# A graph network's first sums: constant matmuls in TensorE's waits, and tile 5 of x turned behind group 2

## The edit

TensorE gets extra matmuls of a constant table (iota2, 128 rows by 256 columns, bf16) by its own first 128 columns, into the PSUM bank of tile 0 of x, which ScalarE has copied out by then and nobody reads again. Four stand behind the transpose of the first half of the keys, seven behind the second, two behind group 0, four behind group 1 and four behind group 3. Ahead of the key transposes TensorE also waits for the table and for the copy of tile 0. Tile 5 of x is transposed behind group 2 rather than group 3, and ScalarE copies it at the same place in its own order.

```diff
         turn_at = {6: half + 2, 7: half + 3, 12: half + 4}
         high_at = {5: half, 8: half + 1, 9: half + 2, 10: half + 3, 11: half + 4}
         low_at = {7: half, 10: half + 1, 11: half + 2, 12: half + 3, 13: half + 4}
+        early_cols = {EARLY - 3: half, EARLY - 1: half + 1}
         w1_at = {CHG[1] + t: t for t in range(HT)}
         assert EARLY == half and NT == half + 5 and max(cols_at) < CHG[1] and CHG[1] + HT <= NG and 2 + DT <= x_bank(half)
 
@@ -574,8 +575,8 @@
                 x_turn(k)
             for g in range(EARLY):
                 group_out(g)
-                if g >= EARLY - 2:
-                    x_turn(half + g - (EARLY - 2))
+                if g in early_cols:
+                    x_turn(early_cols[g])
             act.wait_ge(flag_set, 1)
             bad = act.value_load(flag[0:1, 0:1], min_val=0, max_val=1)
             with act.If(bad == 0):
@@ -1151,9 +1152,18 @@
             for k in range(half):
                 x_cols(k)
             pe.wait_ge(start_set, 2)
+            flat = iota2[:, :, :].rearrange("p a b -> p (a b)")
+
+            def between(n):
+                for _ in range(n):
+                    mm(ps[:, x_bank(0), 0:2 * P], flat[:, 0:P], flat, start=True, stop=True)
+
+            pe.wait_ge(const, 6)
+            pe.wait_ge(xT_set, 1)
             for c in range(2):
                 pe.wait_ge(rel_set, c + 1)
                 nc.tensor.transpose(ps[:, c, 0:NW], rel[0:NW, c * RUN:(c + 1) * RUN], ident[0:NW, 0:NW]).then_inc(rel_T, 1)
+                between((4, 7)[c])
 
             def count():
                 pe.wait_ge(n_out_set, 2)
@@ -1199,8 +1209,10 @@
                 build(g)
                 if g == 0:
                     count()
-                if g >= EARLY - 2:
-                    x_cols(half + g - (EARLY - 2))
+                if g in early_cols:
+                    x_cols(early_cols[g])
+                elif g < EARLY - 1:
+                    between((2, 4, 4, 4)[g])
             pe.wait_ge(flag_set, 1)
             bad = pe.value_load(flag[0:1, 0:1], min_val=0, max_val=1)
             with pe.If(bad == 0):
```

## What the kernel has to compute

```python
edge_index = jnp.stack([src, dst])
# layer 0
src, dst = edge_index
agg = jax.ops.segment_sum(x[src], dst, num_segments=N)
h = (1.0 + eps) * x + agg
h = jax.nn.relu(batch_norm(h @ W1 + b1, g1, be1))
h = jax.nn.relu(batch_norm(h @ W2 + b2, g2, be2))
x = layernorm(x + x + h)
# layer 1
h = jax.nn.relu(x @ W1b + b1b) @ W2b + b2b
out = layernorm(x + h + jax.ops.segment_sum(h[col], row, num_segments=N))
```

## The kernel as it stood

| what | us |
|---|---|
| median of 3 runs | 254.96 |
| the profiled execution, its time / its span | 255.28 / 253.1 |
| TensorE busy in the span | 231.9 (92%) |
| TensorE's waits for the keys ahead of their two transposes | 1.06 and 1.37 |
| TensorE's wait for the one-hots of groups 0, 1, 2, 3 | 1.93, 0.64, 0.46, 0.47 |
| matmuls of group 5 / first matmul of the sums, start | 24.69 / 25.14 |
| one sum matmul of 250 columns, start to start, at 25.5 / at 27.4 | 0.21 / 0.12 |
| granted TensorE clock at 14 to 16 / 17 to 26 / 27 to 34 | 1.00 / 0.50 / 1.00 |
| VectorE idle between 26.5 and 32.1: for ScalarE, TensorE, TensorE, ScalarE | 0.40, 0.30, 0.56, 0.20 |

### Its profile

The page is one execution under the profiler, slowest core; times in us unless marked ns, Lnnn a source line. Parts: engine busy times, 40 slices in busy tenths (PEclk is TensorE's granted clock), DMA queues, the critical chain, the costliest instruction groups (busy, mean ns, idle before and its releaser), DMA issues.

```text
span 253.1 us, 3841 instructions
## 1 busy us (share of the span) xinstructions
PE 231.9 (92%) x1433; PEld 199.4 (79%) x1433; DVE 159.3 (63%) x369; ACT 134.0 (53%) x226; POOL 84.5 (33%) x75
## 2 busy tenths in 40 slices
PE   0837999999999999999999999999999699999991
PEld 0826998777888888888888888888889698888970
DVE  1769799873966343455555237361789989685374
ACT  0726674654867067454555406353735537935473
POOL 5510000003920006565655400404096449501241
PEclk9975999999999999999999999999999889999998
DMA  4378600000066501111000195505049900000334
GB/s 107 143 228 223 165 3 0 4 0 5 0 261 245 181 0 44 41 41 41 3 0 0 29 213 104 104 3 104 1 78 162 209 0 0 3 0 0 128 123 157
DMA packets 32323, 19.96 MB, mean 79 GB/s; under 512 B 21928, under 2 KB 27085, under 8 KB 32303
## 3 DMA queue, kind: packets, MB, share of 16 engines
q1 hardware_dynamic: 31796, 19.45, 29.2%
q0 software_dynamic: 160, 0.13, 0.2%
q10 hardware_dynamic: 346, 0.10, 0.2%
HBM read 8.51 MB, written 5.92 MB: 57 GB/s over the span
## 4 chain that ended last, share of the span: by engine, by line
PE 66%; DVE 14%; DMA 7%; ACT 7%; issue 2%; SPq 1%; POOL 1%; DVEq 0%
PE ps L1249 22%; PE ps L1193 17%; PE ps L1312 9%; PE ps L1330 6%; PE ps L1266 5%; PE ps L1279 4%; DMA plane_T<-planes 3%; DVE xT L964 2%; DVE hot_s L817 2%; PE ps L1173 2%; ACT xr L678 2%; DMA src_i<-in_src 2%; DMA pairs<-pair 2%; ACT planes L669 1%; DVE small_t L919 1%
## 5 line engine op out<-in xcount | busy, mean ns | idle before, releaser
L919 DVE BATCH_NORM_STATS2 small_t<-ps 128x6 f32<-128x500 f32 (+1 forms) x36 | 21.6, 600 | 41.4 <-PE ps L1249 25.2
L1193 PE MATMUL ps<-AT,xh 128*128 128x500 f32 (+2 forms) x120 | 43.2, 370 | 0.0
L1193 PE MATMUL ps<-AT,xl 128*128 128x500 f32 (+2 forms) x120 | 41.4, 355 | 0.0
L1249 PE MATMUL ps<-h0h,wh 128*128 128x500 f32 (+1 forms) x96 | 33.9, 353 | 0.0
L1249 PE MATMUL ps<-h0h,wl 128*128 128x500 f32 (+1 forms) x96 | 33.9, 353 | 0.0
L1249 PE MATMUL ps<-h0l,wh 128*128 128x500 f32 (+1 forms) x96 | 33.8, 352 | 0.0
L470 POOL TENSOR_TENSOR wl<-w1s,wh 128x512 fp32r<-128x512 f32 x8 | 10.1, 1302 | 47.2 <-ACT AT L544 47.2
L475 POOL TENSOR_TENSOR wl<-w2s,wh 128x512 fp32r<-128x512 f32 x8 | 11.1, 1384 | 43.9 <-ACT wh L646 43.9
L1193 PEld LDWEIGHTS ps<-AT,xh 128*128 128x128 f32 (+1 forms) x120 | 23.1, 192 | 2.7
L1193 PEld LDWEIGHTS ps<-AT,xl 128*128 128x128 f32 (+1 forms) x120 | 23.1, 192 | 2.7
L544 ACT ACTIVATE AT<-ps 128x500 fp32r<-128x500 f32 x25 | 14.7, 590 | 18.4 <-PE ps L1173 18.1
(11 more groups left out here) (144 smaller groups left out, 497.7 us busy)
## 6 DMA issues: line engine op xcount, KB each, us to landing
turns<-half_out SPq DMA_DIRECT2D x10, 320.0 KB, 2.2
out<-x SPq DMA_DIRECT2D x9, 256.0 KB
w1s<-in_L_gnn_W SPq DMA_DIRECT2D x4, 512.0 KB, 6.0
w2s<-in_L_gnn_W SPq DMA_DIRECT2D x8, 256.0 KB, 2.8
xs<-in_x SPq DMA_DIRECT2D x1, 1280.0 KB, 7.8
xs<-in_x SPq DMA_DIRECT2D x1, 1024.0 KB
lws<-in_L_gnn_W SPq DMA_DIRECT2D x1, 512.0 KB, 4.9
lw2s<-in_L_gnn_W SPq DMA_DIRECT2D x1, 512.0 KB, 4.2
```

The source lines that it names most:

```text
L919: link(nc.vector.bn_stats(stats[:, 6 * c:6 * c + 6], ps[:, zbank(t, c), 0:c1 - c0]))
L1193: last = mm(o, part[0:r, k, d * P:d * P + P], AT[0:r, k, c0:c1], start=(k == 0 and j == 0), stop=(k == NT - 1 and j == 1))
L1249: last = mm(ps[:, zbank(t, c), 0:c1 - c0], w[:, t, d * P:d * P + P], h[c][:, d, :], start=(d == 0 and j == 0), stop=(d == DT - 1 and j == 2))
```

## Timing with the edit

The kernel needs nearly the same time, 0.43% less.

With the change the kernel takes 253.78 us (median of 11 runs, 253.16 to 254.16) against 254.86 us before (median of 11 runs, 253.91 to 255.85). The ratio is 0.9957, with a 95% interval of 0.9941 to 0.9973: 1.08 us less. The highest time of a run falls by 1.69 us and the lowest by 0.75 us.

What follows compares the result with a forecast made beforehand. It took TensorE, slowed to half clock ahead of the first sums and busy almost without a break afterwards, as the bound. Group 7 starting 1.26 us earlier gave 254.96 - 1.26 = 253.7 us, range 253.1 to 254.5.

Steps and rivals of the forecast that it cites:

- The cause: Between key transposes and first sums TensorE waits for VectorE's one-hots and works at half clock; added matmuls fill the waits.
- the sum: Group 7 starts at 27.25 rather than 28.51, 1.26 us earlier; nearly all reaches the end: 254.96 - 1.26 = 253.7 us.
- the waits are spent at half clock: Between key transposes and first sums: granted clock 0.50, TensorE about half busy; a tile's four transposes take 1.09 us, later 0.60.
- the slow work lies on the path: Group 5's late start (24.69, tables complete at 24.22) and slow first sums count, since TensorE is busy almost without break afterwards.
- without loss: After the first sums: nothing later is tied to an absolute time, so nearly all of the 1.26 us should reach the end.
- the clock then stays at 1.00, or is back well before 24 us: Ahead of group 5: with waits filled, full clock gives 1.28 us per group with eight sums, 0.44 us per tile's transposes.
- the forecast's way to a slower kernel: Clock stays 0.50: four added matmuls cost about 0.84 us, group 5 some 0.4 us later, about 255.4 us; slower by over 0.2%: 0.06.
- moving tile 5 into a wait of 0.47 us: Tile 5's transposes behind group 2 use a wait of 0.47 us; then VectorE sets group 5's start, about 24.25.
- group 5 starts as soon as its one-hot tables are complete, at 24.25: At group 5, the first summed group: VectorE sets the start, at about 24.25 instead of 24.69.
- 27.25: Forecast start of group 7: 24.25 + 2 x 1.28 + 0.44 = 27.25, rather than 28.51.
- 1.26: Microseconds by which group 7 was to start earlier, 27.25 rather than 28.51; nearly all was to reach the end.

Runs made afterwards that it cites:

- no branch: The whole change with TensorE's read of the flag and its branch ahead of group 5, and the general path on TensorE, taken out: 252.80 us, 0.9922 of the kernel before.

## Looking back

### Why the prediction was right, and where it was not

The kernel came out at 253.78 us; 253.7 had been forecast, with a range of 253.1 to 254.5. The cause was named rightly. Of the steps to the sum one held only in part and two were wrong.

**The main cause is the clock, and it is the added matmuls that shorten its slow stretch.** With them alone, tile 5 of x back in its old place, the kernel took 253.71 us, 0.9954 of the kernel before (0.9937 to 0.9971). With the move of tile 5 alone it took 254.58 us, 1.0004 of it (0.9982 to 1.0025). With the same number of added matmuls at the same places, 8 columns each instead of 256, it took 254.25 us, 0.9981 (0.9961 to 1.0001), and in its profiled run the clock was at 0.50 from 15.1 to 25.4 us. The runs' median clock rose from about 0.975 to 0.982. Runs of the kernel before with the higher clock are as fast as the changed one: six with a mean granted clock of 0.981 to 0.984 have a median of 253.78 us, and so do the eight runs of the changed kernel at 0.980 to 0.984.

**That the waits are spent at half clock, and that the slow work lies on the path: right.** In the profiled run before, the granted clock was 0.50 (1.2 GHz) from 16.3 to 26.5 us, and four transposes cost 1.09 us there and 0.60 us later. Group 5, the first group whose counts are summed, took 2.10 us with its eight sums, mostly at that clock. In the run with the change the pace was full from 18.6 us on, and it took 1.28: these 0.82 us are nearly all of the 0.88 us by which group 7 started earlier. The last sums began at 59.33 instead of 60.20, and the last addition into xT, the transposed x, at 196.84 instead of 197.71: the 0.87 us went through some 137 us of work without loss, as the forecast said that it would.

The profiled run before is a bad case, though. Where the clock was back at 25.2 or 25.4 us (with the move alone, and with the added matmuls of 8 columns), the last sums began at 59.63, and against those the change gives only 0.30 us. In the profiled runs the cost of the slow stretch follows when it ends, ahead of the first sums or behind them.

**That the clock then stays at 1.00, or is back well before 24 us: right in part.** It was so in the profiled run with the change. With the added matmuls alone a profiled run still fell to 0.50 at 21.0 us and was back at 24.4; four added matmuls then took 0.82 us and group 3 came 0.24 us late, as the forecast's way to a slower kernel had it, but group 5 started at 24.65 all the same. The forecast read one trace as if every run had the same slow stretch. In three profiled runs without added matmuls the fall came at 16.3, 18.1 and 18.3 us, and of 11 runs each the times of the unchanged kernel spread over 1.9 us, those of the changed one over 1.0 us. The gain is an average over that: 1.69 us between the highest times of the two kernels, 0.75 us between the lowest. By the Trainium skill, page "TensorE: Matmul & The Clock Gate", section "Part 1: The HAM clock gate (the "warmup" mystery)", "the default state is throttled, and activity releases the throttle", and the window in which that activity is watched is free-running and is not reset when a kernel starts. A fall that moves by 2 us between runs whose work up to there is the same agrees with that.

**That moving tile 5 into a wait of 0.47 us helps: wrong.** It moved work off a stretch where TensorE was late, but 12 runs with the move alone are no faster, and those with the added matmuls alone are as fast as with both. At the full clock a tile's 0.44 us and a group's 0.27 us fit into VectorE's pace of 1.07 us a group behind either group.

**That group 5 starts as soon as its one-hot tables are complete, at 24.25: wrong by 0.38 us.** It started at 24.63, 0.06 us earlier than before, where the forecast had counted on 0.44. VectorE's chain was 0.1 us later in that run, and 0.29 us passed after the tables were complete, against 0.06 us for other groups: TensorE reads a flag and branches there. Before, that was hidden, since the transposes ahead of group 5 kept TensorE until 24.69. With the branch taken out group 5 started 0.10 us after its tables. So group 7 came at 27.63 and not at 27.25, 0.88 us earlier than before and not 1.26.

**Why the sum held nevertheless.** Between the two profiled runs the span fell by 1.2 us: 0.87 from the first sums, and 0.27 because an addition of VectorE near 197 us overlapped a copy of GpSimd for 0.81 us instead of 1.08, which no step of the forecast contained. Nor did it contain a second fall of the clock near 200 us, behind TensorE's wait for that addition. Five of the seven profiled runs have it, before and with the whole change among them, and the one with the added matmuls alone does not; from that addition to the end that run took 54.4 us, the one with the whole change 55.1. Such a difference is over half of the gain, and how often each kernel has the fall is not known. So how much of the 1.08 us between the medians comes from the first sums stays open. Two steps were too generous, the spread of the runs and all that lies after 196 us were left out; that they nearly cancel is luck.

What also stays open: without TensorE's branch and the general path behind it the changed kernel took 252.80 us and the unchanged one 253.87, about 0.9 us less each. In the changed kernel's profiled runs the first sums give only 0.15 us of that, and the rest shows after 196 us. In the unchanged kernel's they began 0.76 us earlier, but there the clock was back at 24.9 us instead of 26.5.

### What to carry to other kernels

Where a stretch with half-empty waits comes ahead of TensorE's main work, look at the pace of its matmuls there as well as at its idle time. Dummy work in the waits bought back 0.9 us here, where a reordering bought nothing, and it was the work that counted, not the number of instructions. Ask when the clock is back, since it was the full queue behind the waits that paid for a late return. Take the gain from many runs and read their clocks beside their times, since one trace shows one place at which the clock fell, and go through the whole trace for other places. Before counting on a start "as soon as the operands are there", look for a branch ahead of it that a slower predecessor has hidden.

### What the runs showed that was not expected

In these traces the granted clock starts at 1.00, whatever the pace. In the trace with the change the windows say 1.00 from 13 to 18 us, while the added matmuls of 256 columns took 0.24 us each; in the run with the added matmuls alone the same seven took 0.93 us instead of 1.70. Early in a kernel the lengths of the matmuls tell the clock, and the column does not.

VectorE's addition of two SBUF tiles and GpSimd's copy took turns. In all seven traces the addition (two parts, of 750 and 500 columns) began inside a copy of 1.23 us. In five of them the two parts took 2.46, 2.53, 2.19, 2.25 and 1.61 us with overlaps of 1.08, 1.16, 0.81, 0.87 and 0.23 us (before, 8 columns, whole change, move alone, no branch): the length less the overlap is 1.37 or 1.38 us each time, and in the other two as well, while the copy's length stays as it is. The Trainium skill, page "SBUF — State Buffer", section "SBUF: two separate sides", calls the port pair that these two engines share "an exclusive lock, not a bandwidth split"; the constant difference agrees.

Taking a read of a flag, a branch and the path behind it out of TensorE's program was worth nearly as much as the change, 0.87 us in the kernel before (0.9963 of it, 0.9944 to 0.9982); by which way is open.
